# Feed-forward phase: another order of the tensor engine's and the scalar engine's work within a turn

### What does this kernel compute?

```python
for l in range(L):                                   # L = 2
    ...
    x = _ln(y + x, fln_w[l], fln_b[l])               # y: circular convolution over the sequence
    h = jax.nn.gelu(jnp.einsum('bsh,hf->bsf', x, d1_w[l]) + d1_b[l], approximate=False)   # 64 -> 256
    h = jnp.einsum('bsf,fh->bsh', h, d2_w[l]) + d2_b[l]                                   # 256 -> 64
    x = _ln(h + x, iln_w[l], iln_b[l])
```

### Which lines change?

PE's order in a turn was: transpose in (tile `s`), up `ck` 0 (`s-1`), keep and down (`s-2`), transpose out (`s-5`, last layer only), up `ck` 1 (`s-1`), transpose back (`s-3`). It becomes: transpose in (`s`), transpose back (`s-3`), keep (`s-2`), transpose out (`s-5`), down (`s-2`), both up groups, now of tile `s` of the same turn. ACT's order was: copy to z, Gelu 0, copy to c2, out, Gelu 1, square. It becomes: copy to z, square, out, copy to c2, Gelu 0, Gelu 1. The buffers, the number of instructions and DVE's code stay.

```diff
                 def step(s, k):                       # tensor engine
-                    m, d, b, o = s - 1, s - 2, s - 3, s - 5
+                    d, b, o = s - 2, s - 3, s - 5
                     if exists(s, NT):
                         pe.wait_ge(scaled_ready, s + 1)
...
                         mm.then_inc(z_turned, 1)
-                    if exists(m, NT):
-                        pe.wait_ge(z_ready, m + 1)
-                        up(m, 0)
+                    if exists(b, NT):
+                        pe.wait_ge(c2_ready, b + 1)
+                        at_least(pe, back_done, b - 1)
+                        for q in range(SEQ_TILE):
+                            mm = pe.transpose(pback[1 - k][0:NJ, q * PC:(q + 1) * PC],
+                                              c2[:, 1 - k, q * NJ:(q + 1) * NJ], G.ident[:])
+                        mm.then_inc(back_turned, 1)
                     if exists(d, NT):
                         at_least(pe, c2_ready, d)
                         pe.matmul(pv[:, 0:COLS], G.keep[:, layer, :], z[:, d % 3, :], start=True, stop=False,
                                   skip_group_check=True)
-                        pe.wait_ge(gelu_done, 4 * d + 4)
-                        ... (the four down-projection matmuls)
-                        mm.then_inc(down_made, 1)
                     if last and exists(o, NT):
                         pe.wait_ge(back_done, o + 1)
                         at_least(pe, z_ready, min(s + 1, NT))
                         at_least(pe, out_ready, o)
...
                         mm.then_inc(out_turned, 1)
-                    if exists(m, NT):
-                        up(m, 1)
-                    if exists(b, NT):
-                        ... (the transposes back)
+                    if exists(d, NT):
+                        pe.wait_ge(gelu_done, 4 * d + 4)
+                        ... (the four down-projection matmuls)
+                        mm.then_inc(down_made, 1)
+                    if exists(s, NT):
+                        pe.wait_ge(z_ready, s + 1)
+                        up(s, 0)
+                        up(s, 1)

                 def step(s, k):                       # scalar engine
                     if exists(s, NT):
...
                         act.activation(z[:, s % 3, :], pz[:, 0:COLS], ACT.Identity).then_inc(z_ready, 1)
-                    if exists(m, NT):
-                        gelu(m, 0)
+                    if exists(b, NT):
+                        ... (square of pback)
+                    if last and exists(o, NT):
+                        ... (out)
                     if exists(d, NT):
                         act.wait_ge(down_made, d + 1)
...
-                    if last and exists(o, NT):
-                        ... (out)
-                    if exists(m, NT):
-                        gelu(m, 1)
-                    if exists(b, NT):
-                        ... (square of pback)
+                    if exists(s, NT):
+                        gelu(s, 0)
+                        gelu(s, 1)
```

More of the change, by code:

```diff
@@ L793, in step @@
                         mm.then_inc(out_turned, 1)
-                    if exists(m, NT):
-                        up(m, 1)
-                    if exists(b, NT):
[L797 to L802, removed]
+                    if exists(d, NT):
+                        pe.wait_ge(gelu_done, 4 * d + 4)
+                        for ck in range(2):
+                            for par in range(2):
+                                mm = pe.matmul(pv[quad(par), 0:COLS], G.d2c[:, layer, ck, :],
+                                               g[:, k, 2 * ck + par, :], start=False, stop=(ck == 1),
+                                               skip_group_check=True)
+                        mm.then_inc(down_made, 1)
[3 more added lines that the diff above has]
+                        up(s, 1)
                 run_unrolled(pe, NT, 5 if last else 3, step)
@@ L820, in step @@
                         act.activation(z[:, s % 3, :], pz[:, 0:COLS], ACT.Identity).then_inc(z_ready, 1)
-                    if exists(m, NT):
-                        gelu(m, 0)
+                    if exists(b, NT):
+                        act.wait_ge(back_turned, b + 1)
+                        at_least(act, back_done, b - 1)
+                        act.activation(square[:, 1 - k, :], pback[1 - k][0:NJ, :], ACT.Square).then_inc(square_ready, 1)
+                    if last and exists(o, NT):
+                        act.wait_ge(out_turned, o + 1)
+                        act.activation(G.t_flat[:, o * COLS:(o + 1) * COLS], pz[:, 0:COLS], ACT.Identity,
+                                       bias=G.vec[:, 8 + layer:9 + layer],
+                                       scale=G.out_scale[:, layer:layer + 1]).then_inc(out_ready, 1)
                     if exists(d, NT):
@@ L827, in step @@
                                        bias=G.d2bc[:, layer:layer + 1]).then_inc(c2_ready, 1)
-                    if last and exists(o, NT):
[L829 to L832, removed]
-                    if exists(m, NT):
-                        gelu(m, 1)
-                    if exists(b, NT):
-                        act.wait_ge(back_turned, b + 1)
-                        at_least(act, back_done, b - 1)
-                        act.activation(square[:, 1 - k, :], pback[1 - k][0:NJ, :], ACT.Square).then_inc(square_ready, 1)
+                    if exists(s, NT):
+                        gelu(s, 0)
+                        gelu(s, 1)
                 run_unrolled(act, NT, 5 if last else 3, step)
```

### What does the profiler show before the change?

The page is one execution under the profiler, slowest core; times in us unless marked ns, Lnnn a source line. Parts: engine busy times, 40 slices in busy tenths (PEclk is TensorE's granted clock), DMA queues, the critical chain, the costliest instruction groups (busy, mean ns, idle before and its releaser), DMA issues. The chain is left out here.

```text
span 1753.6 us, 29344 instructions
## 1 busy us (share of the span) xinstructions
PE 1464.1 (83%) x9713; PEld 762.1 (43%) x9713; DVE 975.0 (56%) x2925; ACT 822.1 (47%) x1347; POOL 318.9 (18%) x322
## 2 busy tenths in 40 slices
PE   3435443879997979996899887999899899999998
PEld 1211111853334934442465554666466533333332
DVE  3231111148885178885677764999455555555554
ACT  1132222137673147775788873666433333333332
POOL 7777750000000000002000003333255100000000
PEclk9655555989998989997899996999899879999999
DMA  4899998210000200002000000111000000000000
GB/s 69 44 56 64 54 47 29 67 51 1 1 2 15 85 5 2 1 1 76 1 2 2 2 2 21 49 48 48 28 0 0 0 7 19 19 25 19 19 19 31
DMA packets 61345, 45.21 MB, mean 26 GB/s; under 512 B 10042, under 2 KB 54211, under 8 KB 61112
## 3 DMA queue, kind: packets, MB, share of 16 engines
q1 hardware_dynamic: 54840, 37.25, 15.1%
q0 software_dynamic: 6400, 6.57, 5.9%
HBM read 21.96 MB, written 6.81 MB: 16 GB/s over the span
## 5 line engine op out<-in xcount | busy, mean ns | idle before, releaser
L493 POOL DMA_INDIRECT e_rows<-in_item_emb_dram,e_ids x200 | 188.9, 944 | 63.2 <-issue 60.0
L812 ACT ACTIVATE f_g<-f_pf,gelu_b 128x400 f32<-128x400 f32 x256 | 139.1, 601 | 17.2 <-PE f_pf L756 15.2
L1657 DVE TENSOR_SCALAR x_hm<-x_pf,x_b 128x512 f32<-128x512 f32 x100 | 75.1, 751 | 120.5 <-PE x_pf L1560 120.5
L674 PE MATMUL c_po<-region,toep 100*100 (+3 forms) x1024 | 120.5, 279 | 24.9 <-PEq L449 14.1
L1616 ACT ACTIVATE x_hm<-x_pf,x_b 128x512 f32<-128x512 f32 x100 | 68.7, 687 | 132.8 <-PE x_pf L1560 132.8
L674 PEld LDWEIGHTS c_po<-region,toep 100*100 100x100 f32 (+1 forms) x1024 | 116.9, 175 | 28.5 <-issue 28.3
L756 PE MATMUL f_pf<-f_z,d1c 64*64 64x400 f32 x1024 | 117.7, 532 | 0.0
L1560 PE MATMUL x_pf<-x_xn,x_w1c 64*128 64x512 f32 x400 | 114.8, 651 | 0.0
L858 DVE BATCH_NORM_STATS2 f_stats<-conv_out 100x6 f32<-100x64 f32 x512 | 108.6, 220 | 0.0
L1567 PE MATMUL x_po<-x_hm,x_w 128*64 128x512 f32 x400 | 107.6, 620 | 0.0
L970 POOL TENSOR_TENSOR a_wbase<-a_wbase,ident 128x128 f32<-128x128 f32 x2 | 1.2, 622 | 570.7 <-DMA a_wbase<-in_r_base_dram 570.7
(11 more groups left out here) (257 smaller groups left out, 3119.0 us busy)
## 6 DMA issues: line engine op xcount, KB each, us to landing
toep<-lag_kernels SPq DMA_DIRECT2D x32, 314.1 KB
region<-e_x SPq DMA_DIRECT2D x100, 64.0 KB
out_dram<-x_outs SPq DMA_DIRECT2D x25, 256.0 KB, 2.0
r_wa<-expert_w SPq DMA_DIRECT2D x64, 64.5 KB, 1.8
r_wb<-expert_w SPq DMA_DIRECT2D x64, 64.5 KB, 1.8
e_rows<-in_item_emb_dram,e_ids POOLq DMA_INDIRECT x200
expert_w<-in_r_w_dram SPq DMA_DIRECT2D x1, 2193.0 KB, 8.1
e_dft<-in_dft_dram SPq DMA_DIRECT2D x1, 315.6 KB
```

The costliest lines, as they stand in the source:

```text
L493: pool.indirect_dma_start(rows[:, t % SLOTS, q * HID:(q + 1) * HID], None, D["item_emb"], bass.IndirectOffsetOnAxis(ap=ids[:, token:token ...
L674: mm = pe.matmul(po[k][bank][0:NJ, (2 * po_par + ch) * NB:(2 * po_par + ch + 1) * NB], toep[0:rows, k, 2 * bank + ch, a:a + SEQ - 1:2], G. ...
L812: act.activation(g[:, n % 2, 2 * ck + par, :], pf[2 * ck + par][:, 0:COLS], ACT.Gelu, bias=G.gelu_b[:, layer, ck:ck + 1]).then_inc(gelu_do ...
L1657: dve.tensor_scalar(hm[:, 1, ck, :], pf[1][:, :], b1[:, ck:ck + 1], 0.0, ALU.add, ALU.max).then_inc(relu1, 1)
```

### How fast was the old version?

| | |
|---|---|
| time, median of 3 runs (lowest to highest) | 1748.63 us (1746.66 to 1750.01) |
| the profiled execution's own time | 1755.39 us |
| span of the profile | 1753.6 us |
| PE / DVE / ACT busy, share of the span | 83% / 56% / 47% |
| feed-forward of layer 0, first to last up or down matmul | about 382 to 550 us |
| feed-forward of layer 1 | about 630 to 805 us |
| layer 0, 440 to 460 us: PE / DVE / ACT busy of 20 us | 19.74 / 17.64 / 14.18 |
| layer 1, 720 to 740 us: PE / DVE / ACT busy of 20 us | 20.00 / 17.11 / 14.64 |
| granted PE clock in both windows | 1.00 |
| layer 0, starts of the down-projection (L782) | 453.79, 458.75, 464.04 us |
| layer 0, PE starts within one turn: keep L777, down L782, up L756, back L800, in L769, up L756, next keep | 452.92, 453.79, 455.29, 456.12, 456.60, 457.05, 457.88 us |
| layer 1, PE starts within one turn: out L791, up L756, back L800, in L769, up L756, keep L777, down L782, next out | 721.60, 722.09, 722.92, 723.41, 723.85, 724.68, 725.55, 727.04 us |
| layer 1, ACT starts: Gelu pair, square, copy to z, Gelu pair | 723.06, 724.03, 724.51, 724.89 us |

### What happened to the run time?

Faster: a run takes 1.2% less time than it did.

| | before | changed |
|---|---|---|
| time, median of 4 runs (lowest to highest), us | 1749.32 (1746.66 to 1750.82) | 1727.30 (1724.13 to 1733.95) |
| the profiled execution's own time, us | 1755.39 | 1733.95 |
| span of the profile, us | 1753.6 | 1732.1 |

The ratio is 0.9881 with a 95% interval of 0.9849 to 0.9912. The kernel became 22 us (1.2%) faster, by the interval 15 to 26 us; 1740 us had been forecast, with 1731 as the lower end of the range.

A forecast was written before the change was run, and what follows sets the result against it. The prediction took the tensor engine as nearly full in both layers, with a new ring through the shared bank in layer 1. From 1748.6 us, less 11.5 (layer 0), plus 3 (layer 1), ends even: 1740 us, between 1731 and 1750 us.

The forecast's parts named there:

- the mechanisms inside the turns: Layer 0: early square ends a wait, form changes fall from five to three; layer 1: a new ring eats the saving.
- the ends of the pipeline stay about even: Start and end of the pipeline in both layers: claimed about even, with no term in the sum.
- forecast 4.75 us a turn and 11.5 us gained: Layer 0: the turn falls from a mean of 5.12 us by 0.37 us, times 31 turns.
- The ring from back transpose over square, reduce and scaled tile to the transpose in: Layer 0: the early square gives this chain over 2 us of slack, ending a 0.35 us wait every other turn.
- the tensor engine's work was put at 4.7 us: Layer 0: tensor engine's work per turn with three tile form changes instead of five, down from 4.96 us.
- the vector engine's own turn was put at 4.70 us: Layer 0: vector engine's turn, 5.0 to 5.3 us less its 0.26 to 0.59 us of waiting.
- 31 turns were counted as gaining alike: Layer 0: 0.37 us less a turn, times 31 turns, for 11.5 us gained.
- The estimate of 0.1 to 0.16 us: Tensor engine: estimated cost of one change of tile form, from lone up group 0.83 us and keep 0.87 us.
- a ring of 5.53 us and 3 us lost: Layer 1: Gelus, z copy, handover, transpose out, down, up to Gelu total 5.53 us; 0.09 us a turn lost, about 3 us.
- The case worked out for the other side: Slower case: layer 0 falls only to 4.96 us, layer 1 ring takes 5.8 us, about 1755 us; slower chance 0.13.

### Why was the prediction too cautious?

The forecast was 1740 us, 8.6 us below the kernel before; measured were 1727.3 us, 22.0 us below. The direction and the mechanisms inside the turns held. The step that failed was the one that said the ends of the pipeline stay about even: they gave 9.4 us.

The main cause of the outcome has two parts, both in the order of work within a turn. In layer 0 the turn fell from 5.12 to 4.61 us, and the stretch from the first to the last copy to z became 12.6 us shorter. At the end of each layer, from that last copy to the last result, the last tiles finished earlier, 4.8 us in layer 0 and 4.6 us in layer 1, 9.4 us together. Layer 1's turns gave nothing.

**The ends: "stay about even".** Wrong, and 9.4 of the 13.4 us missed. In the old order the transpose back of tile s-3 stood behind an up group, keep, down and another up group of its turn. In the new order it stands behind the transpose in alone, so each tile is handed to the vector engine most of a turn's work earlier. While turns follow one another this is latency and costs nothing as long as no engine waits for it. After the last tile no further turn hides it, and in layer 0 the vector engine's last three turns start that much sooner: the reduce of tile 29 came 5.25 us behind the last copy to z instead of 10.03 us, and everything behind it took the same 10.3 us. Moving only the transpose back and the square early, in the old kernel, shortened the two tails by 3.5 and 3.1 us. The remaining 2.8 us are put down to the up groups, from the order of the work and not from a run of its own: with both in the tile's own turn, none is left between the last tiles. The prediction gave no reason for its zero. The depth in turns did stay the same (the transpose back still belongs to tile s-3), but its place within the turn moved.

**Layer 0, forecast 4.75 us a turn and 11.5 us gained.** The mechanism was right, the size a little small: 4.605 us a turn and 12.6 us. Both halves were shown. The ring from back transpose over square, reduce and scaled tile to the transpose in was worth 0.16 us a turn: early square and early back transpose alone gave a flat 4.96 us. The grouping of tile forms was worth the 0.35 us from there to 4.605 us: with the square kept early and the transpose in put between the two up groups, which puts two form changes back, 0.30 us of it was gone (4.90 us a turn). The two hang together. With the forms grouped but the back transpose and the square late, the turn was 5.11 us, that of the old kernel (5.12), as the tensor engine only waited longer for the vector engine. The sizes that were off: the tensor engine's work was put at 4.7 us and took 4.61; the vector engine's own turn was put at 4.70 us, from its period less its waits, and it kept up with 4.605 us, busy for 19.20 of 20 us. And 31 turns were counted as gaining alike, where the first seven took 32.6 us before and 32.4 us after. Of that last part most is the clock's and not the order's: the granted clock was 0.83 from 385 to 400 us in the changed kernel's profile, and with the same code of layer 0 at a granted clock of 1.00 the seven turns took 30.6 us.

**What a form change costs.** The estimate of 0.1 to 0.16 us about held: 0.15 us each with two put back, 0.18 us each by the whole 0.35 us. Two up groups back to back take 1.51 us, apart 0.84 us each; keep takes 0.77 us behind a transpose and 0.87 us behind an up group. The Trainium skill, TensorEngine Tiling (Array Packing), section Key Properties, says that changing the tiling mode drains the engine. The trace agrees in kind: the loss stands at the boundary between forms and not between two groups of one form. Behind a change of form the first weight load starts together with the group's first matmul (456.81 us for the up groups), and within one form 0.11 us ahead of it (454.44 and 454.55 us for keep); how much of the loss is a drain and how much the load that is not hidden stays open.

**Layer 1, a ring of 5.53 us and 3 us lost.** The mechanism was right, a ring through four Gelus, the copy to z, the transpose out, the down-projection and the up group: the turn measured 5.467 us against 5.441 before, and the layer lost 0.3 us from first to last copy to z, so the loss was over-stated by 2.7 us. PE's work fell here too, but the transpose out waited until the copy to z, behind four Gelus, had emptied the bank both use. With the transpose out behind the down-projection instead, and one form change more, the turn was 5.10 us and the kernel 1720.3 us. So at least 0.34 us a turn (5.44 - 5.10) were there to be had in layer 1, and the ring took them.

**The sum.** 1.1 us (layer 0), 2.7 us (layer 1) and 9.4 us (ends) make 13.2 of the 13.4 us. A fit this close is in part luck, as the 22.0 us are known to within 15 to 26 us and a slow clock in layer 0's first turns hid some 1.8 us more of gain. The case worked out for the other side (no saving from forms, layer 1 at 5.8 us a turn) was far from what happened; the lower end of the range, 1731 us, held no term for the tails.

### What carries over to other kernels?

Reckon a reordered pipeline in three parts: the turn, the fill and the drain. Where in its turn a tile's last steps stand is worth nothing in the steady state unless an engine waits for them, and nearly a turn's work once per phase (4.8 us here at a turn of 5.1), so follow one tile from its first to its last instruction in both orders. Group tensor work by tile form, but first find which ring sets the turn, because the same grouping gave 0.35 us a turn in layer 0 once the square was early, and nothing while it was late, and nothing in layer 1, where a transpose ahead of independent work waited for a shared bank.

### What did the runs show of the hardware?

- A change of TensorE's tile form (128x128, 128x64, 64x64) cost about 0.15 us at a granted clock of 1.00. An up group (64x64) took 0.84 us alone, and a second one straight behind it only 0.67 us more (1.51 - 0.84). In the profile the first weight load behind a change of form does not start ahead of the group's first matmul (both at 456.81 us), and within a form it does (454.44 against 454.55 us).
- The fill depends on the granted clock. From 385 to 400 us its mean was 0.83, between the levels of 1.2 and 2.4 GHz, in the changed kernel and 1.00 in the run with the transpose out moved in layer 1, whose layer 0 has the same code. The up groups of the second tile were busy for 2.94 us in one and 1.57 us in the other, the second and third turn took 4.53 and 4.94 us against 3.45 and 4.19 us, and first to last copy to z of layer 0 142.96 against 141.12 us. So 1.8 us of a difference can be the clock's alone. In both the engine had waited 6.3 us for the first scaled tile.
